# A decoder layer on 8 cores: the context's rows and value 0 loaded through the Activation engine's DMA queue

## The edit

The loads of `ctx` (256 KB) and of both halves of value 0 (512 KB each) leave SyncE's program. ScalarE issues them before its table load; x, own_kv, const, own_q, key 0 and all later loads stay on SyncE in the same order. Slots, semaphores and the size of each part are the same.

```diff
                 sp.dma_start(x[:], d["x"]).then_inc(s_x, 16)
                 for m in LOADED:
-                    load_matrix(m)
                     matrix = MATRICES[m]
+                    if matrix != ("value", 0):
+                        load_matrix(m)
                     if matrix == ("own_kv", 0):
                         sp.dma_start(const[:], d["const"][:, 2 * P:]).then_inc(s_const, 16)
-                    if matrix == ("own_q", 0):
-                        sp.dma_start(ctx[:].rearrange(flat), d["ctxT"]).then_inc(s_ctx, 16)
...
+                act.dma_start(ctx[:].rearrange(flat), d["ctxT"]).then_inc(s_ctx, 16)
+                m = NUMBER[("value", 0)]
+                for n, landed in enumerate(s_early[m]):
+                    cols = slice(n * MAT // 2, (n + 1) * MAT // 2)
+                    act.dma_start(raw[:, slot(m), cols], d["value"][0][:, cols]).then_inc(landed, 16)
                 nc.scalar.preload_act_table(ACT.Exp)
                 rows_out(1)
```

## What the kernel has to compute

```python
x = x + L0_attn(layernorm(x), w_qkv, w_o)       # causal self-attention, 32 heads of 16, 8 key/value heads, rotary
x = x + L0_xattn(layernorm(x), ctx, mask, ...)  # 32 heads of 128: q = rmsnorm(x) @ w_q.T
                                                # k = ctx @ w_k.T, v = ctx @ w_v.T, position bias, mask
x = x + L0_ffn(layernorm(x), bases, alphas)     # W = sum_k alphas * bases (int8)
```

## The kernel as it stood

| what | value |
|---|---|
| time, median of 3 runs | 163.61 us (163.46 to 163.66) |
| the profiled execution: span of the slowest core (core 5) | 161.2 us (its own time was not recorded apart from the runs above) |
| spans of the other seven cores | 158.6 to 160.3 us |
| granted TensorE clock, mean of each core | 0.998 to 1.000 |
| busy: PE, DVE, ACT | 96%, 74%, 51% |
| HBM read, mean rate | 40.15 MB, 251 GB/s |

### Profiler output for the unedited kernel

The page is one execution under the profiler, slowest core; times in us unless marked ns, Lnnn a source line. Parts: engine busy times, 40 slices in busy tenths (PEclk is TensorE's granted clock), DMA queues, the critical chain, the costliest instruction groups (busy, mean ns, idle before and its releaser), DMA issues.

```text
span 161.2 us, 2926 instructions; the slowest of 8 cores (158.6 to 161.2 us)
## 1 busy us (share of the span) xinstructions
PE 154.7 (96%) x1131; PEld 135.8 (84%) x1131; DVE 119.9 (74%) x196; ACT 82.3 (51%) x209; POOL 4.5 (3%) x14
## 2 busy tenths in 40 slices
PE   7999799999999999999999999999999999999993
PEld 7853487988677798999898998898999999997892
DVE  1345144888897997976879979977979796788972
ACT  3104208868995902439283079291057564769210
POOL 2300000000000012000000000000000000000010
PEclk9999999999999999999999999999999999999999
DMA  5999999999999999999999999999978910000001
GB/s 158 108 372 263 327 333 331 327 305 348 320 312 323 355 331 311 274 316 343 352 328 349 318 281 366 342 344 307 340 258 258 348 59 0 0 0 0 0 4 65
DMA packets 10957, 40.60 MB, mean 252 GB/s; under 512 B 1344, under 2 KB 4672, under 8 KB 6976
## 3 DMA queue, kind: packets, MB, share of 16 engines
q1 hardware_dynamic: 10944, 40.42, 77.2%
HBM read 40.15 MB, written 0.26 MB: 251 GB/s over the span
## 4 chain that ended last, share of the span: by engine, by line
PE 79%; DMA 10%; SPq 4%; DVE 4%; issue 1%; DVEq 0%
PE psum L800 32%; DMA raw<-in_key 10%; PE psum L778 9%; PE psum L779 8%; PE psum L780 8%; PE psum L763 5%; PE psum L949 5%; PE psum L987 4%; SPq L269 2%; PE psum L842 1%; SPq L265 1%; PE psum L860 1%; DVE probsT L519 1%; SPq L288 1%; DVE probs L511 1%
## 5 line engine op out<-in xcount | busy, mean ns | idle before, releaser
L490 DVE TENSOR_TENSOR split_lo<-raw,split_hi 128x1024 fp32r<-128x1024 f32 x32 | 37.9, 1216 | 1.8 <-ACT split_hi L340 1.7
L340 ACT ACTIVATE split_hi<-raw 128x1024 fp32r<-128x1024 f32 x32 | 32.3, 1047 | 0.0
L800 PE MATMUL psum<-ctx,raw 128*128 128x128 f32 x256 | 31.0, 276 | 1.2 <-DMA raw<-in_key 1.2
L800 PEld LDWEIGHTS psum<-ctx,raw 128*128 128x128 f32 x256 | 29.7, 192 | 2.0 <-DMA raw<-in_key 1.0
L800 PE MATMUL psum<-xT,raw 128*128 128x128 f32 x256 | 29.9, 275 | 0.0
L800 PEld LDWEIGHTS psum<-xT,raw 128*128 128x128 f32 x256 | 29.4, 192 | 0.2
L372 ACT ACTIVATE xprobs<-xprobs,xnmax 128x128 f32<-128x128 f32 x32 | 12.5, 391 | 30.0 <-DVE xnmax L539 30.0
L349 ACT ACTIVATE probs<-probs,nmax 128x128 f32<-128x128 f32 x32 | 12.4, 389 | 7.6 <-DVE nmax L513 7.5
L511 DVE TENSOR_TENSOR probs<-psum,causal 128x512 f32<-128x512 f32 x8 | 5.5, 687 | 9.7 <-PE psum L842 9.7
L778 PE MATMUL psum<-split_hi,head_hi 128*128 128x512 f32 x28 | 12.3, 438 | 0.0
L778 PE MATMUL psum<-split_hi,cT_hi 128*128 128x512 f32 x28 | 12.1, 431 | 0.0
(11 more groups left out here) (132 smaller groups left out, 231.2 us busy)
## 6 DMA issues: line engine op xcount, KB each, us to landing
raw<-in_query SPq DMA_DIRECT2D x8, 1024.0 KB, 11.0
raw<-in_out SPq DMA_DIRECT2D x8, 1024.0 KB, 10.0
raw<-in_key SPq DMA_DIRECT2D x7, 1024.0 KB, 13.1
raw<-in_value SPq DMA_DIRECT2D x7, 1024.0 KB, 12.9
pos<-in_pos SPq DMA_DIRECT2D x8, 256.0 KB, 11.2
raw<-in_own_q SPq DMA_DIRECT2D x4, 256.0 KB, 8.0
raw<-in_value SPq DMA_DIRECT2D x2, 512.0 KB, 9.4
raw<-in_key SPq DMA_DIRECT2D x2, 512.0 KB, 13.1
```

The lines of the kernel that those rows point to most:

```text
L340: nc.scalar.activation(half_of(split_hi, PLACE[m] % SPLIT, half), half_of(raw, slot(m), half), ACT.Copy).then_inc(s_hi, 1)
L490: nc.vector.tensor_tensor(half_of(split_lo, PLACE[m] % SPLIT, half), half_of(raw, slot(m), half), half_of(split_hi, PLACE[m] % SPLIT, half ...
L800: ins = nc.tensor.matmul(dst[:, h * P:(h + 1) * P], weights, rows[:, c, :], start=c == 0, stop=c == DC - 1)
```

## Timing with the edit

Slower: a run takes 2.2% more time than it did.

The changed kernel takes 167.26 us (median of 4 runs, 165.90 to 167.79) against 163.62 us (163.46 to 163.66): a ratio of 1.0223, 95% interval 1.0171 to 1.0276. It is 3.6 us slower.

A forecast was written before the change was run, and what follows sets the result against it. TensorE was taken as the bound, 96% of the span. Lateness of 2.0 to 2.4 us less 1.65 us regained gave +0.4 to +0.8 us, raised to +0.9 for other cores: 164.5 us, range 162.3 to 166.2.

The forecast's parts named there:

- own_q's landing in time for TensorE: Opening: own_q's last part lands near 13.4 us, in time for a product beginning near 12.3 us instead of 9.91.
- With the two queues sharing evenly: Opening: own_kv lands once both queues moved 1.5 MB, near 9.6 us; its matmuls start some 2.4 us later.
- the sum in bytes: Opening: own_kv's landing estimated from 1.5 MB moved by both queues, at the earlier kernel's rates, near 9.6 us.
- 2.0 to 2.4: After own_q: TensorE's predicted lateness in us, before the later waits give time back.
- the waiting that followed, 1.65 us: After own_q: waits regained, 0.49 us for value 0's second half, 0.78 for key 0, 0.38 for key 1.
- The other cores lose up to 2 us: Other cores waited less, so lose up to 2 us, but had 0.9 to 2.6 us to the slowest.
- The other side: Opening, 4.5 to 8.5 us: two queues move more, own_kv not late, 1.65 us of waits vanish: about 162.1 us.

## Looking back

### Why the prediction was wrong

The forecast was 164.5 us, range 162.3 to 166.2; measured were 167.26 us, 3.6 us slower. The direction was right, and so was the cause that the forecast named: own_kv and own_q land late behind the moved loads. But one step of it failed, own_q's landing in time for TensorE, and one term, TensorE's clock, was missing.

**The main cause.** ctx and value 0, which TensorE needs from about 14 us on, went in front of what it needs first. Own_kv's matmuls started at 10.57 us instead of 7.36, own_q's ended at 18.54 instead of 13.82 (means of the eight cores), and TensorE, which has no gap later, carried 3.8 us of it to the end of the span. The order suffices for this, without a second queue: with everything on SyncE's queue, but ctx and value 0's first half put in front of own_kv and the second half in front of own_q, the kernel took 167.65 us. With ctx alone on the second queue it took 164.39 us, with value 0 alone 166.70 us. The kernel before took 162.7 to 163.2 us beside them.

**With the two queues sharing evenly, own_kv would land near 9.6 us and its matmuls start 2.4 us later.** Direction right, 0.8 us too small: +3.2 us. The sharing was even. Between 5 and 9 us the queues moved 84 and 85 packets in the mean of the cores, and since own_kv and value 0 both come in rows of 4 KB, nearly equal bytes (0.31 and 0.33 MB). What is even is the number of packets, one for each row: with value 0 in rows of 2 or 8 KB the counts stayed equal and the bytes did not, and own_kv started within 0.2 us of the same time (cores 4 to 7). That the sum in bytes came as near as 0.8 us was therefore in part luck. The Trainium skill (DMA: Bandwidth & Descriptors, "Queues, rings and completion order") says that each DMA engine goes round-robin between its queues, a packet at a time. The trace agrees in this stretch, with 84 against 85 packets. It does not where the second queue's loads were issued only at about 7 us, behind ScalarE's first copy: from 9 to 11 us that queue moved 6 packets against 469 (means).

**Own_q's last part would land near 13.4 us, still in time for a product that begins near 12.3 us.** This is the step that failed. The product began at 14.49 us in the mean and ended 4.7 us late, where I had 2.0 to 2.4. On five of the eight cores TensorE waited 0.6 to 2.7 us for own_q's first part; on two others own_kv's matmuls ran at half the clock and ended only at 14.8 and 15.1 us.

In bytes that first part would have been in time. x, own_kv, ctx, value 0 and the part itself are 2.25 MB (2.36 MB as the profile counts), and the profiled core of the kernel before had moved as much by about 12 us. The changed kernel moved less, 1.86 MB by 11 us and 2.44 MB by 13 us, where the kernel before had moved 2.02 and 2.66 MB (means of the cores). And the part came later than its bytes: on the five cores that waited for it, 2.5 to 3.0 MB had been moved when the product began (summed from the rates of their DMA views). So the landing could be read neither from the bytes nor from the pace of the old order. One place with few bytes can be seen. In front of own_q on SyncE's queue stand the 128 rows of const, 17 KB in all, and from 9 to 11 us the slowest core moved (packets, MB, share of the engines):

```profile
q10 hardware_dynamic: 133, 0.48, 84.8%
q1 hardware_dynamic: 135, 0.03, 9.9%
```

Const's small rows, in turns with value 0's large ones, can explain a part of own_q's lateness at most. With value 0 in rows of 8 KB instead of 4 const landed 0.8 us sooner, and own_q ended at 18.07 us instead of 18.64, still 4.1 us late; with rows of 2 KB const landed as much sooner, but own_q ended at 19.21 us (means of cores 4 to 7). With rows of 8 KB value 0 was through by 11 to 12 us, and SyncE's queue, then alone, moved only 0.24 MB from 11 to 13 us (mean). This is its view on core 6:

```profile
q1 hardware_dynamic: 148, 0.28, 96.0%
```

What sets that pace stays open, and a kernel with const elsewhere was not tried.

**What comes back is the waiting that followed, 1.65 us.** Those waits did vanish, but the core they were read from had waited most. In the mean, 0.8 us came back between own_q's end and key 0 (4.7 us late, then 4.0).

**Not in the sum at all: TensorE's clock.** Longer waits left TensorE idle, and afterwards the granted clock fell to its lower level on some cores in every run. The forecast put this at nothing. In the four runs 21 of 32 core spans had a mean clock under 0.995, and the slowest core was always one of them (165.3, 166.1, 164.2 and 165.8 us). The windows view of core 1, in the profiled run of the changed kernel (length, TensorE busy, granted clock, DMA share, GB/s), shows it. TensorE had stood idle there for 2.2 us before the turn of x's rows, which came at 7.50 us (5.18 before):

```profile
7.00:10.00 3.00, 2.21 (x12) 0.69 0.90 187
10.00:13.00 3.00, 1.60 (x4) 0.50 1.01 276
13.00:16.00 3.00, 3.00 (x12) 0.67 0.96 345
16.00:20.00 4.00, 4.00 (x13) 1.00 1.09 325
```

The eight matmuls of own_kv took 3.73 us there at 0.50, which is 1.2 GHz, against 1.97 us on a core at 2.4 GHz. The Trainium skill (TensorE: Matmul & The Clock Gate, "What's actually happening") gives TensorE just these two clock levels, and the trace agrees, since 0.50 and 1.00 are what whole stretches show. With 24 more filler matmuls in TensorE's gaps the clock stayed at 0.998 or more on all cores, and the kernel took 165.55 us, 1.4% more than the kernel before on that chip. The clock is thus some 1.3 to 1.7 us of the 3.6, and the late loads the rest, about 2 us. The split is rough, since the change and the kernel with fillers were not run side by side. The fillers may themselves have cost a little, and then the clock's part is larger.

**The other cores lose up to 2 us, but had 0.9 to 2.6 us in hand.** The other seven lost 2.5 to 5.6 us, and the core that had been slowest lost 1.4. With the clock kept up, each core still lost (mean span 163.4 against 159.8 us), but the slowest lost less than the mean, since the spread went from 2.6 to 1.2 us. So the slack is real: in these profiled executions a mean loss of 3.6 us costs the slowest core 2.6.

**The other side.** That two queues move more in the slow stage between 4.5 and 8.5 us did not come about. From 5 to 9 us they moved 0.65 MB together (mean of the cores), and one queue 0.62 MB before.

### What to carry to other kernels

Here a second DMA queue did not add to the opening's bandwidth (0.65 MB against 0.62 from 5 to 9 us); it changed who went first. Before a load is moved to the head of a free queue, list what it will stand in front of, and give the landings behind it a wide range: here neither their bytes nor the pace of the old order gave them. Ask for the first part that the busy engine needs, too, not only for the last. Where fillers keep TensorE's clock up, a later landing has a second price: the gaps it opens must be filled again, or the slowest core pays at half the clock.

### What the runs showed of the hardware that I had not expected

- While own_kv shared with value 0, the pace was set in packets. From 7 to 9 us cores 4 to 7 moved 108, 103 and 102 packets each in the mean with value 0 in rows of 2, 4 and 8 KB, and 0.28, 0.41 and 0.61 MB with them. That is no general limit: from 5 to 9 us SyncE's queue alone moved 400 packets before the change, and the two together 168 after it, with 0.62 and 0.65 MB. What makes this stage slow stays open.
- A load issued on an empty second queue did not begin at once. With ScalarE issuing between 4.0 and 7.6 us, after x had landed, its queue moved 0.4 packets per core before 9 us, while SyncE's moved 371 from 5 to 9 us. Issued at 0.8 us, it had 27 packets moved by 3 us. What holds it back was not tested.
- Issuing took time of the engine that did it. Two loads of value 0 took ScalarE 0.94 us at 1.2 us, but 2.71 us at 4.5 us (core 6), beside SyncE's issues; its table load and its first copy waited behind them.
